# Two-layer graph kernel: the store of a turn's counts waits for the next turn's first addition

**Profiler page.** How to read it: one execution, slowest core, us unless ns; L and a number is a source line. 1 busy time by engine, 2 the same in 40 slices (tenths; PEclk the granted TensorE clock), 3 DMA queues, 4 the chain that set the end, 5 groups by cost and what they waited for, 6 DMA issues and landing times. The chain is left out here.

```text
span 6687.9 us, 62572 instructions
## 1 busy us (share of the span) xinstructions
PE 3522.5 (53%) x21148; PEld 1679.5 (25%) x21148; DVE 3299.4 (49%) x4723; ACT 2724.7 (41%) x2907; POOL 2961.7 (44%) x3134
## 2 busy tenths in 40 slices
PE   1443444444444444444344444444444459999998
PEld 0111111111111111111111111111111128888887
DVE  3555545444444444555554544444444564444444
ACT  1433434333333333343343333333333345555554
POOL 6555555555555555555555555555555510000000
PEclk6665656565555656565565656555565569999999
DMA  2222222222222222222222222222222249999997
GB/s 57 92 92 92 92 92 92 92 92 87 80 87 90 92 81 86 92 92 92 92 92 92 92 92 92 89 79 85 91 91 76 92 151 328 325 326 326 328 327 253
DMA packets 269133, 867.70 MB, mean 130 GB/s; under 512 B 90218, under 2 KB 140218, under 8 KB 252602
## 3 DMA queue, kind: packets, MB, share of 16 engines
q1 hardware_dynamic: 169107, 815.98, 32.5%
q0 software_dynamic: 100000, 51.40, 5.0%
HBM read 486.77 MB, written 380.38 MB: 130 GB/s over the span
## 5 line engine op out<-in xcount | busy, mean ns | idle before, releaser
L166 POOL DMA_INDIRECT rows<-in_x,src_t x3125 | 2960.0, 947 | 2436.8 <-DMA dst_t<-in_dst 1503.3
L638 ACT ACTIVATE big<-built 128x980 bf16<-128x980 f32 x1500 | 1812.1, 1229 | 3108.4 <-remote 2215.0
L704 PE MATMUL built<-x_parts,b_hot 100*128 100x490 bf16 x3000 | 1356.3, 554 | 3057.6 <-ACT big L638 1526.5
L704 PEld LDWEIGHTS built<-x_parts,b_hot 100*128 100x128 bf16 x3000 | 223.0, 109 | 4062.7 <-issue 2162.4
L427 DVE TENSOR_TENSOR sum_ps<-sum_ps,rows 128x416 f32<-128x416 f32 x250 | 143.7, 575 | 2091.3 <-ACT sum_ps L616 2026.3
L684 PE MATMUL agg<-hot,msg 128*128 128x512 bf16 x3125 | 1015.2, 483 | 11.4 <-DVE msg L457 11.4
L1078 PE MATMUL applied<-counts,x_parts 128*96 128x160 bf16 x12250 | 916.3, 233 | 18.1 <-DVE x_parts L890 18.1
L1078 PEld LDWEIGHTS applied<-counts,x_parts 128*96 128x96 bf16 x12250 | 880.4, 123 | 79.3 <-issue 19.4
L146 DVE TENSOR_TENSOR x_parts<-iota_ps,hk_g 100x3920 bf16<-100x3920 f16 x375 | 820.3, 2188 | 0.0
L1034 ACT ACTIVATE counts<-built 128x980 bf16<-128x980 f32 x496 | 594.6, 1240 | 387.2 <-PE built L1061 387.2
L146 DVE TENSOR_TENSOR hot<-iota_ps,s_hi 128x5252 bf16<-128x5252 f16 x250 | 692.9, 2772 | 0.0
(11 more groups left out here) (132 smaller groups left out, 1420.3 us busy)
## 6 DMA issues: line engine op xcount, KB each, us to landing
stash<-big SPq DMA_DIRECT2D x125, 2940.0 KB, 8.5
counts<-stash SPq DMA_DIRECT2D x250, 1470.0 KB, 8.7
rows<-in_x,src_t POOLq DMA_INDIRECT x3125
edge_t<-in_edge_attr SPq DMA_DIRECT2D x61, 800.0 KB
big<-in_dst SPq DMA_DIRECT2D x1, 1562.5 KB
big<-in_src SPq DMA_DIRECT2D x1, 1562.5 KB
src_t<-in_src SPq DMA_DIRECT2D x61, 24.8 KB
dst_t<-in_dst SPq DMA_DIRECT2D x61, 24.8 KB
```

The lines of the kernel that those rows point to most:

```text
L166: gp.indirect_dma_start(rows_d[:, j, :], None, nodes, bass.IndirectOffsetOnAxis(ap=src_d[:, j:j + 1].bitcast(U32), axis=0),).then_inc(s, 16)
L638: sc.activation(stage[:, slot % 2, q, :, d0:d0 + 2 * SPAN].rearrange("p c (b d) -> p b c d", b=2), built[n % 2][:, :, 0:KEYS].rearrange("p ...
L704: last = te.matmul(built[n % 2][:, b, 0:KEYS], b_hot[:, r, t, :], key_hot[:, r, t, :], start=True, stop=True)
```

**Starting point.**

- time, median of 3: 6687.56 us (6685.42 to 6695.63)
- the profiled execution's own time / span: 6689.69 us / 6687.9 us
- TensorE busy: 3522.5 us (53%)
- VectorE busy: 3299.4 us (49%)
- GpSimd busy: 2961.7 us (44%)
- ScalarE busy: 2724.7 us (41%)
- gathers, first layer: 3125 x 947 ns
- evictions of counts, first layer: 1500, 1812.1 us in all

**Reference program.**

```python
def layer_0(x, edge_feat, eps, src, dst):
    m = jax.nn.relu(x[src] + edge_feat)                      # the first layer gathers rows and adds edge features
    neigh = jax.ops.segment_sum(m, dst, num_segments=N)
    return (1.0 + eps[0]) * x + neigh

def layer_1(x, src, dst):
    out_deg = jnp.clip(segment_sum(ones, src), 1.0)
    in_deg = jnp.clip(segment_sum(ones, dst), 1.0)
    x = x * jax.lax.rsqrt(out_deg)[:, None]
    return segment_sum(x[src], dst) * jax.lax.rsqrt(in_deg)[:, None]

x = _layernorm(x + layer_0(x, edge_attr_32, eps, src, dst))
x = _layernorm(x + layer_1(x, src, dst))
```

**Modification.** SyncE no longer issues the store of turn g as soon as the twelfth piece is in place. It then also waits until VectorE has added the first half of the rows in turn g+1 (the counter `z_sum[0]`). The marker between the two waits only lets two waits stand one behind the other.

```diff
                             if builds(g):
                                 sp.wait_ge(z_counts[BP - 1], g + 1)
+                                sp.sem_inc(s_mark, 1)
+
+                                sp.wait_ge(z_sum[0], g + 1)
                                 sp.dma_start(stash[slot % 2][bass.ds(u * 2 + slot // 2, 1), :, :, :, :].squeeze(0).rearrange("p q h x -> p (q h x)"),
                                              stage[:, slot % 2, :, :, :].rearrange("p q c d -> p (q c d)")).then_inc(z_stash[slot % 2], 16)
```

**Predicted.** The prediction took the first layer's loop of gathers plus gap, 86 us a pair, as the bound. Plain dependences summed to zero; with part of the ReLU wait gone it forecast 6680 us, range 6600 to 6745.

**After the run.** Run time stayed within half a per cent, up by 0.27%.

The changed kernel took 6705.0 us (median of 21 runs, 6695.1 to 6711.5) against 6685.5 us before (21 runs, 6681.7 to 6695.6): ratio 1.0027, 95% interval [1.0021, 1.0034], slower by some 18 us (19.5 us between the medians). The forecast of 6680 us had the wrong sign; its range of 6600 to 6745 held the time.

The account below looks back on a forecast made before the run.

Parts of the forecast that it names:

- on plain dependences the sum is zero: First layer's paired turns: the store leaves at about 2071.3 instead of 2070.20, next loads wait for a later copy, nothing removed.
- The idle time of 5.52 us before a turn's first eviction: In the gap between gathers: no dependence seen for it; if the store causes it, a later store may let the eviction slip by.
- The price of the wait for the ReLU: VectorE's wait, 106.3 us over 73 waits: some 52 us in 46 pairs winnable, or 70 us over 62 pairs at most.
- The rival that put all behind the idle time 1.1 us later in each pair, 70 us: In 62 pairs, idle time ends with the store, delaying all behind it: plus 70 us, 6755 us; chance of slower 0.26.

Follow-up runs that it names:

- even turns' stores, long met: Against the kernel before, even turns' stores (first and last turn excepted) wait on their own turn's add, already done: 6698.1 us against 6691.9, ratio 1.0010.

**Why the prediction was wrong.**

**The main cause.** The kernel became 0.27% slower for two reasons. (1) The last of the 125 stores now leaves 12.1 us after the last eviction instead of at once, and VectorE waits for it to land before it clears a buffer that shares the stage's memory: 7.4 us in the traces (from 13.4 to 20.8 us), and 8.5 us (ratio 1.0011) when that one store alone has the new wait. (2) With the new wait before the other 124 stores and not before the last, the kernel took 10.5 us more (1.0014). That is about the sum of +19 us with the wait in even turns alone (1.0027) and -9 us in odd turns alone (0.9987). The cause of (1) is shown; the mechanism of (2) stays open.

**The step that failed: "on plain dependences the sum is zero".** It was argued from one pair of turns in the middle of the loop, where a stage buffer is wanted a whole turn later. It is right there and wrong in the last turn, where VectorE's order differs (11.5 us between the last eviction and the add) and where the stage buffer is wanted at once for x. The code before the change shows both: the branch for the last turn puts the one-hots ahead of the add, and its clearing waits for both stores' counters. The term left out was the store's delay, 12.1 us, plus the 8.7 us from the store to the clearing, less the 13.4 us that were there anyway: 7.4 us.

**The idle time of 5.52 us before a turn's first eviction.** The prediction asked whether the store causes it, and hoped that a later store would let the eviction slip by. The store's place doesn't set it. In all 60 gaps after the first, that eviction starts between 8.1 and 8.9 us after the last gather ends, in the trace before as in the trace after, wherever the store lies. Two gaps of the kernel after show it; the columns are start, us, and what ended the idle time. Here the add comes late:

```profile
1986.68 0.95 POOL L166 DMA_INDIRECT rows<-in_x,src_t  x1 [0.31 <-issue]
1994.13 1.26 ACT L641 ACTIVATE big<-built 128x980 bf16<-128x980 f32 x1 [6.50 <-remote]
...
1995.76 1.26 ACT L641 ACTIVATE big<-built 128x980 bf16<-128x980 f32 x1
1995.83 0.60 DVE L427 TENSOR_TENSOR sum_ps<-sum_ps,rows 128x416 f32<-128x416 f32 x1 [30.88 <-ACT sum_ps L619]
...
1996.45 0.34 SPq L572 DMA_DIRECT2D stash<-big  x1
1996.86 0.51 ACT L626 ACTIVATE msg<-sum_ps 128x416 bf16<-128x416 f32 x1
1996.93 2.19 DVE L146 TENSOR_TENSOR x_parts<-iota_ps,hk_g 100x3920 bf16<-100x3920 f16 x1
...
1999.04 0.59 DVE L432 SCALAR_TENSOR_TENSOR sum_ps<-sum_ps,msg 128x416 f32<-128x416 f32 x1
...
2012.66 0.95 POOL L166 DMA_INDIRECT rows<-in_x,src_t  x1 [25.03 <-DMA dst_t<-in_dst]
```

And here it comes early, with the store 4.0 us after the last gather's end instead of 8.8:

```profile
2245.82 0.94 POOL L166 DMA_INDIRECT rows<-in_x,src_t  x1 [0.30 <-issue]
2248.37 1.25 ACT L641 ACTIVATE big<-built 128x980 bf16<-128x980 f32 x1 [12.11 <-remote]
...
2250.14 0.60 DVE L427 TENSOR_TENSOR sum_ps<-sum_ps,rows 128x416 f32<-128x416 f32 x1 [36.54 <-ACT sum_ps L619]
...
2250.77 0.35 SPq L572 DMA_DIRECT2D stash<-big  x1
2251.24 2.19 DVE L146 TENSOR_TENSOR x_parts<-iota_ps,hk_g 100x3920 bf16<-100x3920 f16 x1
2254.88 1.26 ACT L641 ACTIVATE big<-built 128x980 bf16<-128x980 f32 x1 [4.84 <-remote]
2255.97 0.51 ACT L626 ACTIVATE msg<-sum_ps 128x416 bf16<-128x416 f32 x1
...
2256.51 0.60 DVE L432 SCALAR_TENSOR_TENSOR sum_ps<-sum_ps,msg 128x416 f32<-128x416 f32 x1 [3.08 <-ACT msg L626]
...
2270.22 0.94 POOL L166 DMA_INDIRECT rows<-in_x,src_t  x1 [23.45 <-DMA dst_t<-in_dst]
```

Both times a turn's first eviction comes 8.1 us after the last gather's end (1986.68+0.95+8.13 = 1995.76; 2245.82+0.94+8.12 = 2254.88). What differs is VectorE's add, at 8.2 us in the first and 3.4 us in the second. The gap's length goes with it. Where the add starts less than 7 us after the last gather, the gap is 23.7 us on average in the trace before (23.6 after); in the trace before it is 24.4 us with the add at 7.5 to 8 us, 25.1 at 8 to 9 us, and 25.8 above 9 us. The lines show how: with the late add VectorE is still at its one-hots when the ReLU (L626) is done, and reaches L432 without a wait; with the early add it waits 3.08 us there.

**The price of the wait for the ReLU.** The prediction took this wait for the most that could be won, 52 us over 46 gaps, or 70 us in all. The wait did shrink, from 106.3 to 84.3 us over 4000 us, and the gaps didn't. The price was also too high: in the same stretch some 34 us over 18 waits stood in the gaps, and 9 us over 9 after the change; the rest stood in the other turns. It is slack between ScalarE's ReLU, which keeps its distance to the last gather, and VectorE's arrival at it. A wait becomes shorter when the waiting engine comes later, and nothing is gained by that. The kernel with the waits in odd turns alone shows the other direction: the wait in the gaps grew to 72 us over 25 waits, and that kernel was the only one faster than before.

**The rival that put all behind the idle time 1.1 us later in each pair, 70 us.** It fell with its premise. (Added to the 6687.6 us of before, 70 us make 6758 us, not 6755, and both lie outside the forecast's own range.) What the loop does show is a shift in how often and how far the add is late. Of the 59 gaps between the first and the last, this table has those where the add starts 7 us or more after the last gather, what they last on average, and GpSimd's waits for ids in all. It is read from one trace of each kernel.

| new wait before | late gaps | their mean | waits for ids |
|---|---|---|---|
| none (before) | 25 | 24.7 us | 1503.3 us |
| all stores (the change) | 27 | 24.9 us | 1507.2 us |
| the last store | 25 | 24.6 us | 1502.0 us |
| all stores but the last | 28 | 24.9 us | 1507.2 us |
| even turns' stores | 30 | 24.9 us | 1509.5 us |
| odd turns' stores | 19 | 24.7 us | 1497.6 us |
| even turns' stores, long met | 30 | 24.9 us | 1516.2 us |
| even turns' stores, second half's add | 25 | 25.3 us | 1520.5 us |

So in the traces the odd turns' gain goes with fewer late gaps, and part of the even turns' loss with more of them. With the second half's add as the condition there are no more late gaps than before, but they are longer, and 3.9 us of that kernel's 17.2 us of further waiting stand in the loop's very first gap.

**What stays open.** How a wait on SyncE shifts the late gaps isn't settled. It isn't the length of the store's delay: in even turns 1.2 us of it took 1.0027, some 13 us of it 1.0015, and 0.3 us, with a wait long met, 1.0010. The second part of the even turns' loss is in the gathers themselves, 2964.8 to 2966.4 us in all against 2957.9 to 2960.0. It stands in the traces of just the three kernels whose even turns wait for the first half's add (the full change, all but the last store, even turns alone), evenly over all 50 places of a stretch (946 ns against 943.5 on average). It isn't in the traces of the met wait or of the wait for the second half. With one trace of each kernel this is a coincidence, and no cause is shown. Nor do the traces hold all of the even turns' loss: the profiled execution of that kernel was the fastest of its seven, 6701.8 us against a median of 6710.6. The changes of the loop are 0.1 to 0.3% each, so their signs are surer than their sizes, and that they are effects of where instructions fall rather than of the stores isn't ruled out.

**What to carry to other kernels.**

When a wait is added to work that repeats, cost it in the first and the last turn too: there the order of the engines and the next user of the buffer are often others, and a slack of a whole turn can be none. A long idle time without a dependence should first be set against other events in several turns (here it kept a constant distance to the last gather) before the change is given credit for moving it. And a wait that gets shorter is a gain only if what waited behind it starts earlier.

**What the runs showed of the hardware.**

While GpSimd issues its indirect DMAs back to back (0.94 us each, 1.25 us apart), matmuls and their signals part company. In the kernel before, in the order of time:

```profile
2023.07 0.98 PE L704 MATMUL built<-x_parts,b_hot 100*128 100x490 bf16 x2
...
2036.72 1.26 ACT L638 ACTIVATE big<-built 128x980 bf16<-128x980 f32 x1 [9.24 <-remote]
...
2056.95 0.97 PE L704 MATMUL built<-x_parts,b_hot 100*128 100x490 bf16 x2 [7.08 <-issue]
...
2076.10 1.26 ACT L638 ACTIVATE big<-built 128x980 bf16<-128x980 f32 x1 [5.52 <-remote]
```

The matmuls recorded at 2023.07 are those that the eviction at 2036.72 waits for, and those at 2056.95 are evicted only at 2076.10, the eviction with the 5.52 us of idle time. The semaphore's own events in the trace come just ahead of the evictions (2036.69, 2076.08), so the lateness lies before ScalarE. In this trace it sets in 10 to 15 us after the first gather of a stretch, is over 20 us for most matmuls recorded 35 to 45 us after it, and is gone some 8 us after the last gather; in the rest of the gap signals come within 0.1 us of the matmul's recorded end. Whether the matmuls end late or only their signals do, the trace can't tell, since ends of matmuls are modelled. That the gathers cause it is argued from this coincidence alone, since no run takes them away. I had taken the last of this lateness, the 5.52 us, for an effect of the store. Nor had I expected that a long met wait on SyncE in every even turn goes with 6 us over the kernel (1.0010 [1.0001, 1.0019]), and a real wait in every odd turn with -9 us (0.9987 [0.9978, 0.9996]).
